# More edges looked up with matrix products in two layers of a graph network, and the first layer's scatter put between its network's products

## The chip, the cores and the metric

The kernel runs on one NeuronCore of a Trainium2 chip. Time is device microseconds from the start to the end of one execution. Five engines take part: TensorE (PE; its weight loads are listed apart as PEld), VectorE (DVE), ScalarE (ACT), GpSimd (POOL) and SyncE (SP), which here only issues transfers. Each engine works through its own program in order, and they wait for each other at semaphores.

## What is computed

Four layers of a graph network over 3125 nodes with 16 channels and 100000 edges, the edges sorted by destination. Each layer normalises the nodes and adds its result to them:

```python
edge_index = jnp.stack([src, dst])
h = jnp.maximum(_layernorm(x, axis=-1), 0.0)
x = x + _L0_gnn_ref(h, edge_index, W1, b1, W2, b2)      # network per edge, two reflections, scatter to src and dst
h = jnp.maximum(_layernorm(x, axis=-1), 0.0)
x = x + _L1_gnn_ref(h, src, dst, edge_weight)           # w * xi * xj / (5 + 0.9 xi + 0.1 xj), scatter to src
h = jnp.maximum(_layernorm(x, axis=-1), 0.0)
x = x + _L2_gnn_ref(h, edge_index, 0, Wg, W1, b1, W2, b2)  # sum over edges into dst, then a network per node
h = jnp.maximum(_layernorm(x, axis=-1), 0.0)
x = x + _L3_gnn_ref(h, edge_index, edge_attr, ...)      # 16x16 matrix per edge from its attributes, sum into dst
```

The text calls them layer 0, 1, 2 and 3, as the code's index n does.

## The kernel before

The edges stand as 128 partitions by 800 tiles. A chunk is 16 tiles (CT), so each layer has 50 chunks (CHUNKS) or 25 pairs (PAIRS); five blocks (BLOCKS) of ten chunks each are scanned at a time (`scan_block`, L1410), which turns messages to sorted destinations into running sums. Two buffers (index s) alternate between chunks.

**Where the source rows come from.** For each tile POOL issues one indirect transfer (`gather_chunks`, L611) that fetches 128 rows of the node table; `stage_indices` (L601) copies the next chunk's indices once per chunk. In layers 1, 2 and 3 the last PT[n] tiles of a chunk (4, 12 and 4) are looked up instead: SP loads the digits of their sources (`load_digits`), DVE compares them with the table's rows (`columns`, L1362), PE multiplies table and comparison (`pick`, L1831), DVE keeps the right group (`keep_high`, L1373; `keep_high3`, L1588), PE folds it into rows (`fold_unit`, L1845; `fold3`, L2037), and ACT puts them into the gather's buffer (`put_in1`, L829). Layer 0 gathers all 16 tiles.

**Layer 0, one chunk.** ACT packs the gathered rows (`pack`, L809 to L811). PE's `mlp0` turns them (L1764), writes the bias (L1769), makes four first products of 512 columns (L1776) and, after ACT's ReLUs (`hidden0`, L711), sixteen second products (L1783). ACT squares the result (`squares0`, L718), DVE's `messages0` (L1116 to L1144) makes the messages, between whose steps it builds the chunk's 16 one-hots (L1009). ACT then makes the first half of the message (`parts0`, L726), DVE the second (L1453) and the two weighted masks (`weigh`, L1027). PE scatters with 32 products of 448 columns (`scatter`, L1708), closes with `masks_used` (L1714), and goes on to `mlp0` of the chunk two ahead. So PE's order is scatter(c), mlp0(c+2), scatter(c+1), and so on, and DVE's is the message of a chunk, its masks, the next message.

**Layer 1, one chunk.** DVE builds comparison, message (L1150 to L1157), three bf16 parts (L1034 to L1037), half of the one-hots and three masks; ACT builds the other half of the one-hots (`onehots_s`, L740 and L745); PE scatters with 48 products, with the pick of the chunk two ahead in the middle and its fold behind.

## Time and profile before

| | us |
|---|---|
| three runs | 3632.6, 3635.71, 3635.21 (median 3635.21) |
| the profiled execution | 3627.63 |
| its span, first to last instruction | 3625.9 |
| busy: PE, DVE, POOL, ACT | 2763.6, 2773.4, 2442.5, 971.1 |
| mean granted TensorE clock | 0.842 of full speed |

The span falls into stages: about 236 us of preparation, layer 0 up to 1306 us, a step of the nodes, layer 1 from about 1440 to 2255 us, layer 2 to about 2680 us, a step of the nodes, layer 3 to about 3580 us and the end. No engine is busy throughout, so the shares of the whole span say little; each stage is read by itself. A timeline row gives the start, the duration, the engine, line and operation, how many instructions were merged (x), and in brackets the engine's idle time before it with what ended it. A 32-bit product stands as two records.

### The profile page before, as it was taken

How to read it: one execution, taken by the hardware profiler on the slowest of the kernel's cores; microseconds unless marked ns; L12 is line 12 of the kernel's file. 1: busy time of each engine (PE TensorE's matmuls, PEld its weight loads, DVE VectorE, ACT ScalarE, POOL GpSimd, SP SyncE). 2: the span in 40 equal slices, each digit the busy share in tenths (PEclk: the TensorE clock that was granted, in tenths of full speed). 3: DMA queues.
4: the chain of work that ended last, by engine and by line, in shares of the span. 5: the costliest groups of instructions: out<-in, count | busy, mean ns of one | idle time of the engine just before them, and what ended most of it. 6: DMA issues, size and time to landing. Idle time of an engine off the chain costs nothing. (4 is left out here: it accounts for less than half of the span.)

```text
span 3625.9 us, 51737 instructions
## 1 busy us (share of the span) xinstructions
PE 2763.6 (76%) x14742; PEld 2112.8 (58%) x14742; DVE 2773.4 (76%) x5640; ACT 971.1 (27%) x1768; POOL 2442.5 (67%) x2557
## 2 busy tenths in 40 slices
PE   5538888888988830888888888688846989888882
PEld 5426666666666620777777777444423766666661
DVE  8667777778778745988887787688853788888884
ACT  0013222232232200666565555000000212221120
POOL 0287777777777726777777786455541777777775
PEclk8558878888888965999998898899975899999996
DMA  3030010101001003111111110333320122212211
GB/s 110 9 98 8 8 22 8 22 8 22 8 8 22 8 17 106 21 21 20 20 21 18 18 18 12 82 109 108 110 67 16 37 51 37 51 35 53 51 35 24
DMA packets 148359, 137.64 MB, mean 38 GB/s; under 512 B 65313, under 2 KB 130347, under 8 KB 145122
## 3 DMA queue, kind: packets, MB, share of 16 engines
q1 hardware_dynamic: 73378, 111.38, 9.8%
q0 software_dynamic: 74944, 25.85, 7.0%
q8 instruction: 14, 0.23, 0.0%
q14 instruction: 23, 0.19, 0.0%
HBM read 107.04 MB, written 30.02 MB: 38 GB/s over the span
## 5 line engine op out<-in xcount | busy, mean ns | idle before, releaser
L611 POOL DMA_INDIRECT gat<-table,istage x2000 | 2018.2, 1009 | 618.5 <-issue 548.5
L1708 PE MATMUL p_ends<-onehot,stat_m 128*112 128x448 bf16 x4000 | 1028.5, 424 | 174.5 <-DVEq L1459 130.0
L1708 PEld LDWEIGHTS p_ends<-onehot,stat_m 128*112 128x112 bf16 (+1 forms) x4000 | 942.2, 306 | 245.8 <-issue 170.3
L1009 DVE TENSOR_SCALAR onehot<-iota_lo,lstage 128x448 bf16<-128x448 f16 x1200 | 416.7, 361 | 34.4 <-PE p_ends L1708 34.4
L611 POOL DMA_INDIRECT gat<-table2f,istage x200 | 206.7, 1033 | 152.4 <-ACT wide L854 96.6
L788 ACT ACTIVATE hid<-p_pair,b1c 128x512 f32<-128x512 f32 x200 | 126.5, 683 | 497.6 <-PE p_pair L1961 497.6
L1831 PE MATMUL p_pair<-stat_m,tabs 112*112 112x512 f16 x800 | 195.8, 389 | 62.5 <-DVE stat_m L1362 62.5
L740 ACT ACTIVATE ea<-iota_lo,lstage 128x448 f16<-128x448 f16 x200 | 122.1, 658 | 373.1 <-PE p_ends L1708 306.1
L1362 DVE TENSOR_SCALAR stat_m<-onehot,row_lo 112x1536 f16<-112x1536 f16 (+1 forms) x400 | 186.4, 517 | 41.2 <-DVE wide L1621 23.2
L1983 PE MATMUL p_pair<-w2t,hid 128*128 128x256 f32 x800 | 209.8, 408 | 7.8 <-DVEq L1610 7.7
L1776 PE MATMUL p_pair<-xt,w 128*128 128x512 f32 x400 | 207.9, 657 | 0.0
L1783 PEld LDWEIGHTS p_pair<-w,hid 128*128 128x128 f32 x1600 | 188.6, 194 | 24.1 <-issue 24.1
L1783 PE MATMUL p_pair<-w,hid 128*128 128x32 f32 x1600 | 185.0, 275 | 0.0
L1983 PEld LDWEIGHTS p_pair<-w2t,hid 128*128 128x128 f32 x800 | 155.7, 202 | 40.8 <-DVEq L1610 14.0
L1453 DVE TENSOR_TENSOR part_h<-m,part_h 128x256 f16<-128x256 f32 x50 | 62.5, 1251 | 152.6 <-ACT part_h L726 152.6
L660 POOL DMA_INDIRECT starts<-rows,first_edge x56 | 58.6, 1046 | 175.7 <-DVEq L1333 144.2
L711 ACT ACTIVATE hid<-p_pair,b1c 128x512 f32<-128x512 f32 x200 | 137.4, 687 | 127.3 <-PE p_pair L1776 127.3
L1373 DVE SCALAR_TENSOR_TENSOR prod<-onehot,row_high,p_pair 112x1024 f16<-112x1024 f16 x100 | 127.7, 1277 | 53.9 <-PE p_pair L1831 48.0
L1831 PEld LDWEIGHTS p_pair<-stat_m,tabs 112*112 112x112 f16 x800 | 97.8, 132 | 120.6 <-issue 69.6
L1831 PE MATMUL p_pair<-hid,tabs 112*112 112x512 f16 x400 | 98.1, 389 | 86.7 <-DVE hid L1362 86.7
L1027 DVE TENSOR_TENSOR stat_m<-part_b,hmask_s 128x1792 bf16<-128x1792 bf16 x150 | 162.5, 1084 | 1.7
L670 POOL DMA_INDIRECT last_rows<-running,last_edge x84 | 78.4, 933 | 116.6 <-DMA running<-wide 91.9
(295 smaller groups left out, 4580.0 us busy)
## 6 DMA issues: line engine op xcount, KB each, us to landing
onehot<-digits_t SPq DMA_DIRECT2D x100, 336.0 KB, 3.9
gat<-table,istage POOLq DMA_INDIRECT x2000, 2.4
running<-wide SPq DMA_DIRECT2D x15, 1280.0 KB, 4.7
stat_m<-starts SPq DMA_DIRECT2D x10, 1600.0 KB, 6.4
packed<-digits_t SPq DMA_DIRECT2D x50, 224.0 KB, 4.1
onehot<-digits_t SPq DMA_DIRECT2D x50, 224.0 KB, 4.1
starts<-wide SPq DMA_DIRECT2D x1, 8000.0 KB, 23.5
ea<-in_edge_attr_dram SPq DMA_DIRECT2D x50, 125.0 KB
```

Of the source, the lines that this page charges most:

```text
L611: pool.indirect_dma_start(row(s, t, d), None, table, bass.IndirectOffsetOnAxis(istage[:, s, d, t:t + 1], 0)).then_inc(landed[s], 16)
L711: nc.scalar.activation(hid[:, j, :], p_hid[j % 2][:, 0:4 * EP], ACT.Relu, bias=b1c_0[:, 0:1]).then_inc(s_hs[0], 1)
L788: nc.scalar.activation(hid[:, j, :], p_hid[j % 2][:, 0:4 * EP], ACT.Relu, bias=b1c_3[:, 0:1]).then_inc(s_hs[3], 1)
L1009: row = v.tensor_scalar(onehot_row(4, g, 0, k), iota_lo[0:EP, :], lstage[:, s, 0, t:t + 1], None, ALU.is_equal)
L1027: return v.tensor_tensor(out2.rearrange("p (h c) t -> p h c t", h=H), part.unsqueeze(1).to_broadcast((EP, H, C, CT)), mask.unsqueeze(2).to ...
L1362: last = v.tensor_scalar(oht[n][:, s, b, :], lob[n][:, s, 0, :], row_lo[:, b:b + 1], None, ALU.is_equal)
L1373: v.scalar_tensor_tensor(unit_masked(n, u, s), lob[n][:, s, 1, o * EP:(o + tiles) * EP].unsqueeze(1) .to_broadcast((NP, 2, tiles * EP)), r ...
L1708: last = te.matmul(acc, masks[:, s, q, :, g * og + k], onehot_row(ring, g, d, k), start=False, stop=False, skip_group_check=True)
L1776: te.matmul(p_hid[j % 2][:, 0:4 * EP], w1_0[:, j, :], xt[:, :, :].rearrange("p q e -> p (q e)"), start=True, stop=True).then_inc(s_hp[0], 1)
L1783: last = te.matmul(p_ab[s][0:EP, t * 2 * C:(t + 1) * 2 * C], hid[:, j, q * EP:(q + 1) * EP], w2_0[:, :], start=False, stop=True, skip_grou ...
L1831: last = te.matmul(unit_picked(n, u, s)[:, q, :], tabs[:, b, q, :], oht[n][:, s, b, o * EP:(o + tiles) * EP], start=b == 0, stop=b == B - 1)
L1983: last = te.matmul(p_w[j % banks][0:EP, u * OO:(u + 1) * OO], hid[:, j // 2, at:at + EP], w2t_3[:, :, :].rearrange("k o i -> k (o i)"), st ...
```

## The change

Layer 0 now looks up three of its 16 tiles (PT[0]) and layer 1 five instead of four (PT[1]). The gather of layer 0 issues 13 transfers for a chunk, that of layer 1 eleven. Layer 0's table has a seventeenth channel (the root), so its lookup has its own small tables and `pick0`, `keep_high0`, `fold0` and `put_in0`; the fifth tile of layer 1 is a second unit with its own pick, mask and fold.

In layer 0 the order changes on every engine. PE's `period0` scatters chunk c-2 in four groups of eight products that stand between the steps of `mlp0` of chunk c+1, along with pick and fold of chunk c+2. The four first products take only their 32 rows each (tile_position), in three banks. DVE makes the message of chunk c while it builds the second half, masks and one-hots of chunk c-1. ACT builds the one-hots of one group of four tiles (`onehots_s0`) and the copy that DVE made at L1116. The last block's scan now stands right behind the last message, before the last chunk's masks and one-hots.

SP loads the digits of layer 0 between the stores of the running sums. A few small DVE steps prepare the tables before layer 0 (`split_rows0`). Layers 2 and 3 are as before.

```diff
-PT = {1: 4, 2: 12, 3: 4}
+PT = {0: 3, 1: 5, 2: 12, 3: 4}
...
-RING = {1: 2, 2: 3, 3: 1}
+RING = {0: 1, 1: 4, 2: 3, 3: 1}
+CR = C + 1
+HR = H * CR
...
-                gather_chunks(0, table0, (0,), lambda s, t, d: gat[:, s, t, 0:R0], CT)
+                gather_chunks(0, table0, (0,), lambda s, t, d: gat[:, s, t, 0:R0], CT - PT[0])
...
+                nc.scalar.activation(ab[:, :, 0, :], both[:, :, 1, :], ACT.Copy).then_inc(s_squares, 1)
             def parts0(i2, ends_of):
...
+            def onehots_s0(s, chunk):
+                act.wait_ge(s_low[0], chunk + 1)
+                act.wait_ge(s_ohfree[0], chunk * (CT // OG) + (G_ACT + 1))
+                for j in range(2):
+                    for q in range(2):
+                        t = G_ACT * OG + 2 * j + q
+                        last = nc.scalar.activation(far[j][:, q, :], iota_lo[:, :], ACT.Abs,
+                                                    bias=lstage[:, s, 0, t:t + 1], scale=-1.0)
+                    last.then_inc(s_far0, 1)
+                    act.wait_ge(s_far0, chunk * 2 + (j + 1))
+                    for q in range(2):
+                        last = nc.scalar.activation(onehot_row(4, G_ACT, 0, 2 * j + q), far[j][:, q, :], ACT.Relu,
+                                                    bias=ones[0:EP, 0:1], scale=-1.0)
+                last.then_inc(s_ohs0, 1)
...
             def sorted_order():
+                def put_in0(s, chunk):
+                    act.wait_ge(s_folded[0], chunk + 3)
+                    act.wait_ge(s_gfree[0], chunk + 1)
+                    nc.scalar.activation(gat[:, s, CT - PT[0]:CT, 0:CR],
+                                         p_folded0.rearrange("p (t c) -> p t c", c=CR),
...
                 def pack(i, s):
-                    act.wait_ge(s_gat[0][s], (i + 1) * (CT * 16))
+                    act.wait_ge(s_gat[0][s], (i + 1) * ((CT - PT[0]) * 16))
...
+                def squares_late(s, chunk):
+                    act.wait_ge(s_mfree[0], chunk + 2)
+                    squares0(s, chunk)
+                def ahead0(i, s, chunk, behind=True, more=True):
+                    pack(i, s)
+                    hidden0(s, chunk)
+                    if behind:
+                        onehots_s0(s, chunk - 2)
+                    if more:
+                        put_in0(1 - s, chunk + 1)
+                    squares_late(s, chunk)
...
+                with act.Fori(0, PAIRS - 2) as j:
+                    parts0(2 * j + 1, (0,))
+                    ahead0(j + 1, 1, 2 * j + 3)
+                    parts0(2 * j + 2, (0,))
+                    ahead0(j + 2, 0, 2 * j + 4)
...
+                def keep_high0(s, chunk):
+                    dve.wait_ge(s_picked[0], chunk + 3)
+                    dve.wait_ge(s_folded[0], chunk + 2)
+                    v.scalar_tensor_tensor(masked0, lob[0][:, s, 1, :], high_r[:, 0:1], p_picked0,
+                                           ALU.is_equal, ALU.mult).then_inc(s_masked[0], 1)
...
+                columns(0, 0, 0, 0, range(B))
+                columns(0, 0, 1, 1, range(B))
+                keep_high0(0, 0)
+                keep_high0(1, 1)
...
+                tiles0 = {0: (0, 1), 2: (2,), 4: (3,), 6: (8,), 7: (9,), 8: (10,), 9: (11,), 10: (12,), 11: (13,), 12: (14, 15)}
...
+                def split_message(chunk):
+                    dve.wait_ge(s_p1, chunk + 1)
+                    v.tensor_tensor(part_h[:, 1, 0].rearrange("p c t -> p t c"), m[:, :, 0, :],
+                                    part_h[:, 0, 0].rearrange("p c t -> p t c"), ALU.subtract).then_inc(s_split0, 1)
+                def weigh_term(i, s, chunk, q):
+                    dve.wait_ge(s_split0, chunk + 1)
+                    dve.wait_ge(s_sfree[0], chunk + 1)
+                    last = weigh(stat_h[:, s, q], part_h[:, q, 0], i, s, 0)
+                    if q == 1:
+                        last.then_inc(s_stat[0], 1)
+                def chunk0(c, i, s, chunk, i_behind=None, more=True):
+                    behind = i_behind is not None
+                    if behind:
+                        dve.wait_ge(s_ohs0, chunk)
+                        stage_low(i_behind, 1 - s, (0,)).then_inc(s_low[0], 1)
+                    if more:
+                        columns(0, i + 1, s, chunk + 2, range(B))
+                    if behind:
+                        dve.wait_ge(s_low[0], chunk)
+                    def meanwhile(k):
+                        if behind:
+                            if k == 1:
+                                split_message(chunk - 1)
+                            if k in (3, 5):
+                                weigh_term(i_behind, 1 - s, chunk - 1, (k - 3) // 2)
+                        if more and k == 4:
+                            keep_high0(s, chunk + 2)
+                        if behind:
+                            for t in tiles0.get(k, ()):
+                                onehot_tile(0, chunk - 1, 1 - s, t)
...
+                scan_block(c.link, BLOCKS - 1)
...
+                        if k == 7 and more:
+                            keep_high(1, 1 - s, chunk + 1, 1)
...
-                te.matmul(p_ab[s][0:EP, :], ones[0:1, :], b2r_0[0:1, :, :].unsqueeze(1).to_broadcast((1, CT, 2, C)),
-                          start=True, stop=False, skip_group_check=True)
                 pe.wait_ge(s_xts[0], i2 + 1)
                 for j in range(4):
-                    if j >= 2:
-                        pe.wait_ge(s_hs[0], i2 * 4 + j - 1)
-                    te.matmul(p_hid[j % 2][:, 0:4 * EP], w1_0[:, j, :],
-                              xt[:, :, :].rearrange("p q e -> p (q e)"), start=True, stop=True).then_inc(s_hp[0], 1)
+                    if j == 2:
+                        pe.wait_ge(s_hs[0], i2 * 4 + 1)
+                    rows = slice(2 * C * j, 2 * C * (j + 1))
+                    te.matmul(p_hid0[j][:, 0:4 * EP], w1_0[rows, j, :], xt[rows, :, :].rearrange("p q e -> p (q e)"),
+                              start=True, stop=True, tile_position=(2 * C * j, 0)).then_inc(s_hp[0], 1)
+                    if j == 1:
+                        te.matmul(p_ab[s][0:EP, :], ones[64:65, :],
+                                  b2r_0[64:65, :, :].unsqueeze(1).to_broadcast((1, CT, 2, C)),
+                                  start=True, stop=False, skip_group_check=True, tile_position=(64, 0))
+                        between(1)
...
+                    if j < 3:
+                        between(2 + j)
...
+            def pick0(s, chunk):
+                pe.wait_ge(s_oht[0], chunk + 1)
+                pe.wait_ge(s_masked[0], chunk + 1)
+                pe.wait_ge(s_put_in[0], chunk + 1)
+                for k in range(2 * B):
+                    last = te.matmul(p_picked0, tabs_r[:, k % B, k // B, :], oht[0][:, s, k % B, :],
+                                     start=k == 0, stop=k == 2 * B - 1)
+                last.then_inc(s_picked[0], 1)
+            def fold0(s, chunk):
+                pe.wait_ge(s_masked[0], chunk + 2)
+                for k in range(PT[0]):
+                    last = te.matmul(p_folded0[:, k * CR:(k + 1) * CR], masked0[:, k * EP:(k + 1) * EP],
+                                     fold_r[:, :], start=True, stop=True)
+                last.then_inc(s_folded[0], 1)
+            def sorted_layer0():
+                terms = ((0, 0), (0, 1))
+                def period0(s, chunk, behind=True, last=False):
+                    def group(g):
+                        if behind:
+                            scatter_group(0, chunk - 2, s, g, OG, 4, terms, stat_h)
+                    def between(k):
+                        if k == 0 and not last:
+                            pick0(s, chunk + 2)
+                        if k in (1, 2):
+                            group(k)
+                        if k == 3:
+                            if not last:
+                                fold0(s, chunk + 2)
+                            group(3)
+                            if behind:
+                                masks_used(0)
+                    if behind:
+                        pe.wait_ge(s_stat[0], chunk - 1)
+                    group(0)
+                    mlp0(1 - s, chunk + 1, between)
...
-                                pick(1, s, chunk + 2, 0)
+                                for u in (1, 0):
+                                    pick(1, s, chunk + 2, u)
                         masks_used(1)
-                        fold_unit(1, s, chunk + 2, 0)
+                        for u in (1, 0):
+                            fold_unit(1, s, chunk + 2, u)
```

## Rows read from the trace of the kernel before

**Rows 1.** Windows: layer 0; length, busy (instructions) per engine, clock, DMA share, GB/s.

```profile
248.30:1297.40 1049.10, 907.32 (x3870) 681.51 (x3868) 824.08 (x2117) 292.24 (x488) 779.34 (x813) 0.83 0.10 13
```

**Rows 2.** Waits in layer 0, 248 to 1290 us: total, times, longest.

```profile
ACT packed L809 <- DMA gat<-table,istage: 391.3, 48, 14.4
```

**Rows 3.** Timeline of POOL, two successive chunks of layer 0.

```profile
282.16 0.31 POOL L601 COPY istage<-ends 128x32 int32 x1
...
302.58 0.29 POOL L601 COPY istage<-ends 128x32 int32 x1
```

**Rows 4.** Timeline of PE, one chunk of layer 0.

```profile
721.43 0.66 PE L1764 MATMUL p_xt<-identity,packed 128*128 128x128 f32 x4
722.01 1.12 PE L1769 MATMUL p_pair<-b2r,ones 1*128 1x512 f32 x2
723.06 3.89 PE L1776 MATMUL p_pair<-xt,w 128*128 128x512 f32 x8
726.79 3.84 PE L1783 MATMUL p_pair<-w,hid 128*128 128x32 f32 x32
732.67 8.79 PE L1708 MATMUL p_ends<-onehot,stat_m 128*112 128x448 bf16 x32 [2.05 <-DVEq L1459]
```

**Rows 5.** Timeline of DVE, the same chunk of layer 0.

```profile
713.13 0.17 DVE L1020 TENSOR_SCALAR lstage<-lo_s 128x16 f32 x1 [0.77 <-DVE stat_m L1027]
...
728.88 1.25 DVE L1453 TENSOR_TENSOR part_h<-m,part_h 128x256 f16<-128x256 f32 x1 [2.81 <-ACT part_h L726]
...
732.73 0.17 DVE L1020 TENSOR_SCALAR lstage<-lo_s 128x16 f32 x1 [0.25 <-DVE stat_m L1027]
```

**Rows 6.** Timeline of ACT, the same chunk of layer 0.

```profile
727.58 1.27 ACT L726 ACTIVATE part_h<-m 128x256 f16<-128x256 f32 x1
730.66 0.60 ACT L718 ACTIVATE prod<-p_pair 128x512 f32<-128x512 f32 x1 [1.82 <-PE p_pair L1783]
736.19 0.42 ACT L809 ACTIVATE packed<-gat 128x256 f32<-128x256 f32 x1 [4.93 <-DMA gat<-table,istage]
...
736.64 0.40 ACT L811 ACTIVATE packed<-wide 128x256 f32 x1
```

**Rows 7.** Groups of instructions, whole span: count, busy us, mean ns, idle before.

```profile
L1009 DVE TENSOR_SCALAR onehot<-iota_lo,lstage 128x448 bf16<-128x448 f16 x1200 | 416.7, 361 | 34.4 <-PE p_ends L1708 34.4
L1362 DVE TENSOR_SCALAR hid<-packed,row_lo 112x512 f16<-112x512 f16 x200 | 62.2, 371 | 17.4 <-DVE lstage L1020 10.4 <-DMA packed<-digits_t 7.0
L1588 DVE SCALAR_TENSOR_TENSOR prod<-onehot,row_high,p_ends 112x512 f32<-112x512 f16 x50 | 36.8, 736 | 6.8 <-PE p_ends L2029 6.8
L745 ACT ACTIVATE onehot<-ea,ones 128x448 bf16<-128x448 f16 x200 | 122.8, 660 | 3.3
```

**Rows 8.** Timeline of PE, layer 1: half a chunk's scatter.

```profile
1475.45 5.17 PE L1708 MATMUL p_ends<-onehot,stat_m 128*112 128x448 bf16 x24
```

**Rows 9.** Timeline of PE, layer 3: row-tiled, fold and full products.

```profile
3048.35 1.13 PE L1961 MATMUL p_pair<-xt,w1z 32*128 32x256 f32 x8
3049.41 1.08 PE L2037 MATMUL p_xt<-fold_z,prod 112*128 112x32 f32 x8
3050.33 1.97 PE L1983 MATMUL p_pair<-w2t,hid 128*128 128x256 f32 x8
```

**Rows 10.** Windows: the 4.4 us behind PE's wait of 2.05 us.

```profile
732.60:737.00 4.40, 4.33 (x12) 3.67 (x13) 3.19 (x11) 0.81 (x3) 3.47 (x4) 0.51 0.11 9
```

**Rows 11.** Timeline of DVE: start and end of layer 0.

```profile
248.33 0.42 DVE L1116 COPY ab<-p_pair 128x256 f32<-128x256 f32 x1 [11.47 <-ACT prod L718]
...
1297.80 7.20 DVE L1410 TENSOR_TENSOR_SCAN wide<-same,tail,wide  x16 [0.46 <-DVE stat_m L1027]
...
1346.01 0.62 DVE L1423 TENSOR_TENSOR na<-last_rows,has 112x448 f32<-112x448 f32 x1 [39.48 <-DMA last_rows<-running,last_edge]
```

**Rows 12.** Groups of POOL in layer 1, 1460.53 to 2234.74 us (47 chunks).

```profile
L611 POOL DMA_INDIRECT gat<-table,istage x555 | 583.6, 1051 | 162.4 <-issue 146.5 <-DMA gat<-table,istage 8.5 <-POOL istage L601 7.1
```

**Rows 13.** Waits in the same stretch of layer 1.

```profile
DVE mt L1150 <- DMA gat<-table,istage: 81.7, 42, 3.0
```

More of the change, by code:

```diff
@@ L54 @@
 SG = 2
+G_ACT = 1
 SHARED = CT // OG - SG
@@ L820, in sorted_order @@
                 act.wait_ge(s_xd, 1)
-                layer0(pack, (0,), blocks_ready=BLOCKS)
+                put_in0(0, 0)
+                put_in0(1, 1)
+                pack(0, 0)
+                hidden0(0, 0)
+                squares_late(0, 0)
+                act.wait_ge(s_xd, BLOCKS)
+                ahead0(0, 1, 1, behind=False)
+                parts0(0, (0,))
+                ahead0(1, 0, 2)
+                with act.Fori(0, PAIRS - 2) as j:
[3 more added lines that the diff above has]
+                    ahead0(j + 2, 0, 2 * j + 4)
+                parts0(CHUNKS - 3, (0,))
+                ahead0(PAIRS - 1, 1, CHUNKS - 1, more=False)
+                parts0(CHUNKS - 2, (0,))
+                onehots_s0(0, CHUNKS - 2)
+                parts0(CHUNKS - 1, (0,))
+                onehots_s0(1, CHUNKS - 1)
                 square_root(4, stat[:, 2, :], stat[:, 1, :])
@@ L1104, in nodes3, with messages0, step @@
                 dve.sem_inc(s_rows, 1)
-            def messages0(c, s, chunk, xs, xd, rs, rd, to_dst, onehot_tile=lambda t: None):
-                def step(ins, *tiles):
-                    c.link(ins, lambda: [onehot_tile(t) for t in tiles])
+            def messages0(c, s, chunk, xs, xd, rs, rd, to_dst, meanwhile=lambda k: None):
+                def step(ins, k):
+                    c.link(ins, lambda: meanwhile(k))
                 both = p_ab[s][0:EP, :].rearrange("p (t d c) -> p t d c", t=CT, d=2)
@@ L1358, in columns @@
                         dve.wait_ge(s_lob[n][s], (i + 1) * 16)
-                        dve.wait_ge(s_picked[n], (chunk + 1) * UN[n])
+                        dve.wait_ge(s_picked[n], (chunk + (2 if n == 1 else 1)) * UN[n])
                     for b in blocks:
-                        last = v.tensor_scalar(oht[n][:, s, b, :], lob[n][:, s, 0, :], row_lo[:, b:b + 1], None,
+                        last = v.tensor_scalar(oht[n][:, s, b, :], digits_of(n, s)[0:NP, 0, :], row_lo[:, b:b + 1], None,
                                                ALU.is_equal)
@@ new lines, in pair0 @@
+                def pair0(c, i, i_behind, more=True):
+                    n0 = c.n
+                    chunk0(c, i, 0, 2 * i, i_behind, more)
+                    chunk0(c, i, 1, 2 * i + 1, i, more)
+                    assert c.n - n0 == 2 * STEPS0, c.n
+                pair0(c, 0, None)
+                with dve.Fori(0, BLOCKS - 1) as o:
+                    with dve.Fori(0, BP) as k:
+                        j = o * BP + k
+                        pair0(Chain(dve, s_chain[0], o * F0 + k * (2 * STEPS0)), j + 1, j)
@@ L1463, in sorted_order @@
                     assert BP * 2 * STEPS0 + cb.n == F0
+                with dve.Fori(0, BP - 2) as k:
+                    j = k + (BLOCKS - 1) * BP
+                    pair0(Chain(dve, s_chain[0], k * (2 * STEPS0) + (BLOCKS - 1) * F0), j + 1, j)
+                pair0(c, PAIRS - 1, PAIRS - 2, more=False)
+                scan_block(c.link, BLOCKS - 1)
+                dve.wait_ge(s_ohs0, CHUNKS)
+                stage_low(PAIRS - 1, 1, (0,)).then_inc(s_low[0], 1)
+                split_message(CHUNKS - 1)
+                dve.wait_ge(s_low[0], CHUNKS)
+                for q in range(2):
+                    weigh_term(PAIRS - 1, 1, CHUNKS - 1, q)
+                for t in range(CT):
+                    if t // OG != G_ACT:
+                        onehot_tile(0, CHUNKS - 1, 1, t)
                 carried_sums(0, "carry0")
@@ L1700, in scatter_group @@
             def scatter_group(n, chunk, s, g, og, ring, terms, masks, shared=False):
-                if shared and g >= SG:
+                if n == 0 and ring == 4:
+                    if g == G_ACT:
+                        pe.wait_ge(s_ohs0, chunk + 3)
+                    else:
+                        pe.wait_ge(s_oh[0], chunk * (CT // OG - 1) + (g + (g < G_ACT)))
+                elif shared and g >= SG:
                     pe.wait_ge(s_ohs, chunk * SHARED + (2 * SHARED + g - SG + 1))
@@ new lines, in fold0 @@
+            def fold0(s, chunk):
[25 more added lines that the diff above has]
+                    mlp0(1 - s, chunk + 1, between)
+                clear()
+                pe.wait_ge(s_w, 16 * W_LOADS)
+                for s in range(2):
+                    pick0(s, s)
+                    fold0(s, s)
+                mlp0(0, 0)
+                period0(0, 0, behind=False)
+                period0(1, 1, behind=False)
+                with pe.Fori(0, PAIRS - 2) as j:
+                    period0(0, 2 * j + 2)
+                    period0(1, 2 * j + 3)
+                period0(0, CHUNKS - 2, last=True)
+                for chunk in range(CHUNKS - 3, CHUNKS):
+                    scatter(0, chunk, chunk % 2, 4, terms, stat_h)
+                clear(last=True).then_inc(s_done, 1)
@@ L1824, in pick @@
                 o, tiles = UNITS[n][u]
-                if u == 0:
+                if n == 1 or u == 0:
                     pe.wait_ge(s_oht[n], chunk + 1)
-                pe.wait_ge(s_masked[n], chunk * UN[n] + (u + 1))
+                if n == 1:
+                    pe.wait_ge(s_put_in[1], chunk + 1)
+                pe.wait_ge(s_masked[n], chunk * UN[n] + units_done(n, u))
                 for q in range(2):
```

174 lines of the change are left out of this document (114 added, 60 removed).

## The prediction

> **What bounds the kernel now.** First the windows of layer 0: in 1049.1 us POOL is busy 779, PE 907 and DVE 824, and PE runs at 0.83 of its clock [rows 1]. Busy shares leave open who sets the pace, so the waits come next: ACT's pack waits 391 us for the gather, 48 times, most of any wait there [rows 2]. POOL's timeline says why: from one index copy to the next are 20.42 us, sixteen gathers end to end, 1.276 us each [rows 3]. POOL sets the pace. The others are close behind. PE's chunk begins at 721.43 with the transposes and ends with a scatter from 732.67 to 741.46, 20.0 us, of which 2.05 are a wait for the masks [rows 4]; DVE needs 19.6 us from one staging row to the next, of which 2.81 wait for ACT and 0.25 for itself, so 16.5 of work [rows 5]. In layer 1 POOL's gathers and their gaps fill 746 of 774 us, 47 chunks of 16.47 us [rows 12], and DVE waits 81.7 us, 1.74 a chunk, for them [rows 13]. So in both layers fewer gathers help until the next engine is met, and the sum is what that engine allows.
>
> **POOL after.** Three gathers less: 20.42 - 3 x 1.276 = 16.6 us a chunk in layer 0; one less: 16.47 - 1.28 = 15.2 in layer 1 [rows 3, 12].
>
> **DVE in layer 0.** It loses four of 16 one-hots, 4 x 0.36 = 1.4 [rows 7], and the copy of 0.42 [rows 11]; it gains four comparisons of 384 columns, 4 x 0.371 x 384/512 = 1.1, and a mask of 384 columns, 0.736 x 384/512 = 0.55 [rows 7]. That is -0.2: 16.3 us. The half message and the masks now fill gaps between message steps, so the wait of 2.81 us goes. DVE alone would allow 16.3.
>
> **PE in layer 0.** Kept, from rows 4: transposes 0.58, bias 1.05, second products 3.84. Scatter: 24 products take 5.17 us where the clock is full [rows 8], so 32 take 6.9, plus 0.3 for the closing product. The 8.79 us of before stand behind the wait of 2.05 us, after which the granted clock is 0.51, about the lower level of 1.2 GHz, for 4.4 us [rows 4, 10]; with groups between the network's products that wait should go. First products: 3.73 us now (726.79 - 723.06). Row-tiled ones stand only in layer 3: four of 256 columns take 1.13 us, four full ones 1.97 [rows 9], a factor of 0.57, so 2.1 us; bounds are 1.9 (two truly at once) and 3.73 (no gain). Pick: eight products of 384 columns at 5.17/24 x 384/448 = 0.185 us, 1.5 us [rows 8]. Fold: three of the four that take 1.08 us [rows 9], 0.8. Sum 0.6 + 1.05 + 3.8 + 6.9 + 0.3 + 2.1 + 1.5 + 0.8 = 17.1 us at full clock.
>
> The row-tiled products begin and end among full ones, and in layer 3 the next full product starts 0.07 us before the tiled ones' modelled end [rows 9], so a change of mode shows no gap there. By the Trainium skill, TensorEngine Tiling (Array Packing), Key Properties, a change of tiling mode drains TensorE; here that is four changes a chunk, and if each drain cost what one of the row's eight tiled records takes (1.13/8 = 0.14 us) it would add 0.6 us a chunk and 28 us in all. The row speaks against that.
>
> **ACT in layer 0.** New are eight passes for four one-hots at 0.66, 5.3 us [rows 7], a copy of about 0.4 and a put-in of about 0.3; kept are a pack of 0.85 (736.19 to 737.04), half message 1.27, squares 0.6 [rows 6], and the turn and ReLUs that wait for PE. They stand beside PE's groups; sum below 14 us, no bound. The one-hots stand behind the ReLUs and ahead of the put-in; if they run late, the put-in, the squares and with them the ring follow, but they have about 1 us to spare.
>
> **SP and the other queues.** SP loads the digits of a chunk when the mask of the chunk two before is done, so nearly a period ahead of DVE's comparisons; a block's store of the running sums stands behind loads that are issued already, and waits for the scan only. Cost nothing; late loads would hold DVE's comparisons, the pick and PE. POOL has fewer transfers and no new wait. Bounds for both: 0 and one transfer's landing at each of five blocks, some 10 us.
>
> **The ring that I take as the pace.** Queue orders matter more than any sum. ACT squares chunk c+1 only when PE has finished its second products; behind that in ACT's queue stand the copy, the half message of chunk c and the pack of chunk c+2; PE's transposes of c+2 wait for that pack, and everything else of PE's period is queued behind them. While ACT works, 0.6 + 0.4 + 1.27 + 0.85 = 3.1 us [rows 6], PE has only group 0 of the next scatter, 1.7 us, to do. So the ring is PE's period without group 0 and with ACT's chain: 17.1 - 1.7 + 3.1 = 18.5, less about 0.1 for each of three handovers inside ACT, whose passes overlap that much: 18.2 us. PE stands idle 18.2 - 17.1 = 1.1 us in it. DVE's one-hots of the third and last group wait for PE's same groups to free their slots, but its end of message comes about 0.7 us before ACT asks for it. All at full clock; 18.2 x 50 against 20.98 x 50 now.
>
> **Start and end of layer 0.** Before, DVE was free at 236.9 and waited 11.47 us for the first squares [rows 11]; POOL had two chunks in hand, so the gathers lost nothing. Now lookups of chunks 0 and 1 come first, one behind the other through one bank: load of digits, comparisons 1.1, two picks at half clock 2 x 3, two masks 1.1, two folds at half clock 3.2, put-ins 0.6: about 12 us, then pack and network 10 to 13 (721.43 to the squares' end at 731.26 is 9.8, part of it slower without warm clock) and the load's some us: first message at about 265 instead of 248. The first message, with nothing behind it, takes about 9 us rather than a period. Each of four scans inside the loop blocks DVE for 7.2 us and two short steps [rows 11], about 7.9; PE's pick needs the comparisons behind it. Some 2 us are covered, PE's clock falls in the pause for about 2 us: 7 each, 28. At the end the scan follows the last message directly (before, masks of 3.5 us stood between), and the last three scatters and one-hots lie within the 39.48 us that DVE waits for the last rows [rows 11]; were that cover gone they would cost about 20. The small table steps on DVE before layer 0 lie in POOL's 28 row writes; uncovered 4 us. Layer 0's last scan begins at 265 + 9 + 49 x 18.2 + 28 = 1194 instead of 1297.8: **-104 us**.
>
> **Layer 1.** DVE's own work is 16.47 - 1.74 = 14.73 [rows 12, 13]. New: four comparisons by 128 columns wider, 4 x 0.093 = 0.37, and a mask of 256 columns, 0.736/2 = 0.37 [rows 7]: 15.5. Eight picks of 128 columns and two folds cost PE about 0.6, beside DVE; bounds 0 and 1. The comparisons have one buffer instead of two now, so they wait for the pick of the chunk before; message and masks are queued behind. That pick stands in the middle of the scatter two chunks back, about half a period earlier: nothing. POOL allows 15.2. With 15.6: 50 x 0.87 = **-43 us**; bounds -15 (DVE's copies hold up POOL as before) and -61.
>
> **Sum.** 3627.63 - 104 - 43 = 3481 against the profiled execution's own time, which includes 1.7 us around its span. The median of the three runs lies 7.6 us above that execution: 3488.
>
> **Rivals.** *Full overlap*: bias beside the tiled products, drains and handovers at nothing, ring at POOL's pace; 17.0 in layer 0 and 15.25 in layer 1: 265 + 9 + 833 + 20 = 1127, -171, and -61: 3403. For it: row-tiled records overlap [rows 9]. Against: ACT's chain of 3.1 us is longer than group 0.
>
> *The clock falls in every period.* PE's idle of 1.1 us in the ring is less than the 2.05 us behind which it fell to 0.51 [rows 4, 10], but not by much, and waits of semaphores lengthen it. Then 4.4 us run at half rate, 2.2 us more, ring 20.4: 265 + 9 + 1000 + 30 = 1304, +6 in layer 0, -43 in layer 1: 3598. By the Trainium skill, TensorE: Matmul & The Clock Gate, What's actually happening, the throttled state is the default and activity releases it; the rows agree, 0.51 behind an idle stretch.
>
> *Slower*: at PE's fold0 a second wait, for DVE's mask of c+2, opens in the same period, and the clock falls twice, ring 18.2 + 2 x 2.2 = 22.6 at least. 265 + 9 + 1107 + 30 = 1411, +113, with -43: about 3705. It decides from a ring of 21.1 us up, where layer 0 loses what layer 1 gains. Against: by the sums the mask is ready about 2 us before PE asks.
>
> *It doesn't do what it says*: with DVE's comparisons added, POOL's 13 gathers stretch to the old pace. That needs 1.57 us each instead of 1.276. Then layer 0's chunks gain nothing, layer 1's about 25, and the later start takes 17 of it: about 3630, within 0.2%.
>
> **How the numbers follow.** Forecast 0.52, full overlap 0.18, clock 0.20, slower 0.07, stretched gathers 0.03. The forecast's own range is 3440 to 3545 (ring 17.3 to 19.2). For 8 in 10 the range takes in most of full overlap and clock: 3415 to 3595. A change below 0.2% (7 us) is about what measuring this kernel can't tell from none. Faster 0.90, same 0.03, slower 0.07.
>
> **What would show it.** Transposes (L1764's successor) 18.2 us apart in layer 0, with about 1.1 us of PE idle ahead of them that ends with ACT's pack; ACT's wait for the gather gone; granted clock above 0.9 there; first message near 265, last scan near 1194 us; in layer 1 a period near 15.6 with DVE's wait for the gather under 0.5 us; tiled first products in about 2.1 us. Wrong would make it: a clock of 0.83 or less in layer 0, a second wait in PE's period, or gathers above 1.4 us.

## The result, and the profile after

The changed kernel takes 3475.31 us (median of 4 runs, 3465.81 to 3477.55) against 3635.46 us beside it: a ratio of 0.956, 95% interval 0.954 to 0.957. The forecast was 3488 us. Its profiled execution took 3477.18 us (span 3475.4), 150.5 us less than that of before. Three marks divide these: the last scan of layer 0 begins at 1212.44 instead of 1297.80 us (-85.4; forecast -104), from there to layer 1's first message it takes 1.3 us more, layer 1's 49 periods between its first and last message take 743.6 instead of 808.6 us (-65.0; forecast -43), and the rest is 1.4 us shorter. So the total came out near, with both layers off in opposite directions, by 18 and 22 us. Timeline of DVE, start and end of layer 0 (as [rows 11]):

```profile
268.04 0.42 DVE L1226 TENSOR_TENSOR prod<-p_pair,packed 128x256 f32<-128x256 f32 x1 [16.39 <-ACT ab L767]
...
1212.44 7.18 DVE L1554 TENSOR_TENSOR_SCAN wide<-same,tail,wide 128x160 f32<-128x160 f32 x16
...
1261.61 0.62 DVE L1567 TENSOR_TENSOR na<-last_rows,has 112x448 f32<-112x448 f32 x1 [34.36 <-DMA last_rows<-running,last_edge]
```

Windows of the changed kernel, layer 0 from its first message to its last scan (the first row, as [rows 1]), then layer 1; columns as in [rows 1]:

```profile
268.04:1212.44 944.40, 837.53 (x4528) 679.77 (x4529) 797.70 (x2089) 520.94 (x980) 666.11 (x659) 0.92 0.13 21
1358.31:2101.89 743.58, 675.65 (x3628) 604.42 (x3627) 694.55 (x1369) 465.07 (x824) 576.39 (x575) 0.94 0.17 24
```

The clock rose from 0.83 to 0.92, ACT's 391 us of waiting for the gather [rows 2] have no row any more, and DVE's wait for the gather in layer 1 [rows 13] is gone as well. Timeline of PE, one period of layer 0 (it answers to [rows 4]):

```profile
808.93 0.66 PE L1975 MATMUL p_xt<-identity,packed 128*128 128x128 f32 x4 [1.02 <-ACT packed L885]
809.42 1.47 PE L2012 MATMUL p_ends<-stat_m,tabs 112*119 112x384 f16 x8
810.82 0.70 PE L1987 MATMUL p_pair<-xt,w 32*128 32x512 f32 x2
810.83 0.69 PE L1990 MATMUL p_pair<-b2r,ones 1*128 1x512 f32 x1
811.35 0.59 PE L1987 MATMUL p_pair<-xt,w 32*128 32x512 f32 x2
811.36 0.59 PE L1990 MATMUL p_pair<-b2r,ones 1*128 1x512 f32 x1
811.88 2.03 PE L1919 MATMUL p_ends<-onehot,stat_m 128*112 128x448 bf16 x8
813.84 0.69 PE L1987 MATMUL p_e<-xt,w 32*128 32x512 f32 x1
...
823.17 2.00 PE L1919 MATMUL p_ends<-onehot,stat_m 128*112 128x448 bf16 x8
826.19 0.66 PE L1975 MATMUL p_xt<-identity,packed 128*128 128x128 f32 x4 [1.02 <-ACT packed L885]
```

From transposes to transposes are 17.26 us, with 1.02 us of idle that ends with ACT's pack: the ring that the forecast drew, 0.94 us shorter. The bias (L1990) shares its 1.06 us with two tiled products. ACT in the same stretch (as [rows 6]) shows the other side, from the end of PE's second products to the pack's last pass:

```profile
823.43 0.60 ACT L766 ACTIVATE prod<-p_pair 128x512 f32<-128x512 f32 x1 [2.32 <-PE p_pair L1999]
823.93 0.38 ACT L767 ACTIVATE ab<-p_pair 128x256 f32<-128x256 f32 x1
824.19 1.32 ACT L774 ACTIVATE part_h<-m 128x256 f16<-128x256 f32 x1
825.02 0.70 ACT L883 ACTIVATE packed<-gat 128x256 f32<-128x256 f32 x1
825.61 0.22 ACT L884 ACTIVATE rs<-gat 128x16 f32<-128x16 f32 x1
825.72 0.41 ACT L885 ACTIVATE packed<-wide 128x256 f32 x1
```

POOL, between two index copies (as [rows 3]; most of its gathers take 0.94 to 0.97 us and are left out):

```profile
808.14 0.23 POOL L648 COPY istage<-ends 128x32 int32 x1
...
813.56 1.54 POOL L658 DMA_INDIRECT gat<-table,istage  x1 [0.30 <-issue]
815.41 1.71 POOL L658 DMA_INDIRECT gat<-table,istage  x1 [0.30 <-issue]
...
826.08 0.23 POOL L648 COPY istage<-ends 128x32 int32 x1
```

17.94 us for 13 gathers, not 16.6: POOL is slower than the ring. It falls behind by 0.7 us a chunk, lives on its chunks in hand, and catches up where everything else stands still: at the scans. What happens there, SP's queue, DVE and PE at the second scan:

```profile
675.42 0.38 SPq L507 DMA_DIRECT2D running<-wide  x1
676.21 1.65 SPq L524 DMA_DIRECT2D stat_m<-digits_t  x2
```

```profile
667.56 7.19 DVE L1554 TENSOR_TENSOR_SCAN wide<-same,tail,wide  x16
...
683.58 1.01 DVE L1470 TENSOR_SCALAR stat_m<-stat_m,row_lo 112x384 f16<-112x384 f16 x4 [7.26 <-DMA stat_m<-digits_t]
```

```profile
670.29 0.66 PE L1975 MATMUL p_xt<-identity,packed 128*128 128x128 f32 x4 [1.07 <-ACT packed L885]
684.65 2.82 PE L2012 MATMUL p_ends<-stat_m,tabs 112*119 112x384 f16 x8 [13.70 <-DVE stat_m L1470]
```

The digits that DVE compares right behind the scan are issued behind the store of the running sums, which waits for that scan. They land 7.3 us late (6.4 to 7.1 us at the other scans), and PE, whose pick needs the comparisons, stands still 13.7 us. The granted clock falls in that pause to 0.50, the lower level, and stays there while PE goes on, for 8, 9, 20 and 31 us of its work at the four scans. Windows, the longest of these stretches with the end of its pause, columns as in [rows 1]:

```profile
1061.00:1097.00 36.00, 27.84 (x89) 20.37 (x89) 18.11 (x51) 10.05 (x19) 15.74 (x16) 0.50 0.23 56
```

From each of the four scans inside layer 0 to the next scan are 189.65, 190.43, 194.87 and (the last block, eight periods) 159.58 us; ten periods would be 172.6, eight 138.1, so a scan costs 17 to 22 us, not 7.

### The profile page after: what moved, and what is told of

Read it like the earlier page. It is cut to its first block and busy times, and to the rows that moved or that the text cites. A ratio compares the mean times of both kernels' runs of the same rounds, so it can differ in the third digit from the quotient of the medians.

```text
span 3475.4 us, 55173 instructions
## 1 busy us (share of the span) xinstructions
PE 2711.2 (78%) x15942; PEld 2139.3 (62%) x15942; DVE 2780.3 (80%) x5714; ACT 1203.6 (35%) x2268; POOL 2278.2 (66%) x2358
## 3 DMA queue, kind: packets, MB, share of 16 engines
q1 hardware_dynamic: 85628, 123.39, 12.3%
## 5 line engine op out<-in xcount | busy, mean ns | idle before, releaser
L658 POOL DMA_INDIRECT gat<-table,istage x1800 | 1867.0, 1037 | 618.2 <-issue 489.6
L1919 PE MATMUL p_ends<-onehot,stat_m 128*112 128x448 bf16 x4000 | 973.4, 398 | 43.7 <-DVEq L1719 33.0
L1919 PEld LDWEIGHTS p_ends<-onehot,stat_m 128*112 128x112 bf16 (+1 forms) x4000 | 889.5, 305 | 108.8 <-issue 83.1
L1119 DVE TENSOR_SCALAR onehot<-iota_lo,lstage 128x448 bf16<-128x448 f16 x1000 | 357.4, 370 | 94.2 <-PE p_ends L1919 92.9
L853 ACT ACTIVATE hid<-p_pair,b1c 128x512 f32<-128x512 f32 x200 | 126.5, 684 | 490.7 <-PE p_pair L2249 490.7
L1999 PEld LDWEIGHTS p_pair<-w,hid 128*128 128x128 f32 x1600 | 209.1, 204 | 51.6 <-issue 51.4
L1999 PE MATMUL p_pair<-w,hid 128*128 128x32 f32 x1600 | 215.5, 286 | 0.0
L2012 PE MATMUL p_ends<-stat_m,tabs 112*119 112x384 f16 x400 | 84.7, 361 | 145.3 <-DVE stat_m L1470 144.8
L2012 PEld LDWEIGHTS p_ends<-stat_m,tabs 112*119 112x119 f16 x400 | 57.5, 148 | 159.2 <-issue 92.8
L758 ACT ACTIVATE hid<-p_pair,b1c 128x512 f32<-128x512 f32 x150 | 97.2, 682 | 155.7 <-PE p_pair L1987 155.7
L2317 PE MATMUL p_ends<-stat_m,tabs 112*112 112x512 f16 x400 | 105.3, 410 | 52.3 <-DVE stat_m L1470 52.1
```

Of the source, the lines that this page charges most:

```text
L658: pool.indirect_dma_start(row(s, t, d), None, table, bass.IndirectOffsetOnAxis(istage[:, s, d, t:t + 1], 0)).then_inc(landed[s], 16)
L853: nc.scalar.activation(hid[:, j, :], p_hid[j % 2][:, 0:4 * EP], ACT.Relu, bias=b1c_3[:, 0:1]).then_inc(s_hs[3], 1)
L1119: row = v.tensor_scalar(onehot_row(4, g, 0, k), iota_lo[0:EP, :], lstage[:, s, 0, t:t + 1], None, ALU.is_equal)
L1919: last = te.matmul(acc, masks[:, s, q, :, g * og + k], onehot_row(ring, g, d, k), start=False, stop=False, skip_group_check=True)
L1999: last = te.matmul(p_ab[s][0:EP, t * 2 * C:(t + 1) * 2 * C], hid[:, j, q * EP:(q + 1) * EP], w2_0[:, :], start=False, stop=True, skip_grou ...
L2012: last = te.matmul(p_picked0, tabs_r[:, k % B, k // B, :], oht[0][:, s, k % B, :], start=k == 0, stop=k == 2 * B - 1)
```

## Experiments

The first question was whether the ring and SP's queue are what the rows suggest. Four kernels:

**Early digits.** The load for one more pair goes ahead of the store:

```diff
                     load_digits(0, o * BP + (BP + 1))
+                    load_digits(0, o * BP + (BP + 2))
                     store_running(0, o)
-                    with sp.Fori(2, BP + 1) as k:
+                    with sp.Fori(3, BP + 1) as k:
```

> The digits of the pair after next are issued ahead of the store of the running sums instead of behind it. Theory of SP's queue: after each of the four scans inside layer 0 DVE's comparisons wait 6.4 to 7.3 us for digits whose load is issued only after the store, and PE stands still 12.9 to 13.7 us. With the load ahead of the store DVE's wait is gone, PE's pause falls to about 6 us, and the spacing of the scans from 190 to about 183 us: 4 x 7 = 28 us, 3475 - 28 = 3447 us. Theory that the comparisons are late for another reason, the scan itself or the store's traffic: the wait after the scan stays and the time is 3475 us, within 5.

Measured: 3457.09 us, ratio 0.951 (0.948 to 0.954). DVE's wait is gone, PE's pause is half as long. Its DVE behind the second scan, then PE:

```profile
668.84 0.17 DVE L1132 TENSOR_SCALAR lstage<-lo_s 128x16 f32 x1 [0.99 <-DVE tail L1559]
669.05 1.19 DVE L1472 TENSOR_SCALAR stat_m<-stat_m,row_lo 112x384 f16<-112x384 f16 x4
```

```profile
670.29 2.82 PE L2014 MATMUL p_ends<-stat_m,tabs 112*119 112x384 f16 x8 [6.59 <-DVE stat_m L1472]
```

The scans stand 183.72, 191.74, 183.64 and (last block) 149.68 us apart: three blocks are 5.9, 11.2 and 9.9 us shorter than in the changed kernel, where 7 were expected, and one is 1.3 us longer. Behind its scan the clock stood at 0.50 for 34 us (667 to 701 us), two periods, where it was 20 us (673 to 693) in the changed kernel. SP's queue is shown as a cause; the clock takes part of the gain back.

**Pack first.** ACT packs chunk c+2 ahead of the half message of chunk c:

```diff
+                        act.wait_ge(s_msg, chunk - 1)
                     pack(i, s)
+                        parts0(chunk - 2, (0,))
                     hidden0(s, chunk)
...
-                    parts0(2 * j + 1, (0,))
                     ahead0(j + 1, 1, 2 * j + 3)
-                    parts0(2 * j + 2, (0,))
```

> ACT packs chunk c+2 before it makes the half message of chunk c, no longer behind it. Theory of the ring: the half message of 0.8 us leaves the ring, the transposes come 16.4 us apart instead of 17.26 and PE's idle of 1.02 us ahead of them shrinks to about 0.2. POOL, which needs 17.9 us a chunk, then uses up its chunks in hand and ACT's wait for the gather comes back: the scans stand about 183 us apart instead of 190, time about 3447 us; were POOL no limit, 3475 - 48 x 0.85 = 3434 us. Theory that DVE's message sets the pace instead: the period stays 17.26 and the time 3475 us, since the half message is only moved.

Measured: 3429.28 us, 0.944 (0.942 to 0.947). Timeline of PE, the transposes alone, and a wait of ACT in layer 0:

```profile
733.79 0.66 PE L1975 MATMUL p_xt<-identity,packed 128*128 128x128 f32 x4
749.95 0.66 PE L1975 MATMUL p_xt<-identity,packed 128*128 128x128 f32 x4
...
817.10 0.86 PE L1975 MATMUL p_xt<-identity,packed 128*128 128x128 f32 x4 [1.92 <-ACT packed L885]
```

```profile
ACT packed L883 <- DMA gat<-table,istage: 14.9, 10, 3.0
```

The period is 16.16 us with no idle at all: PE is the bound. Some seven such periods behind a scan the chunks in hand are used up, and PE waits for a pack that waits for the gather. The scans stand 182.5, 184.2 and 181.2 us apart, as POOL's 17.9 us say.

**Both at once.** 

> Both edits at once. Theory that POOL comes next: ten chunks cost POOL ten times 17.9 us, so the scans cannot come closer than about 180 us; 3475 - 4 x 10 - 5 = 3430 us, and ACT waits for the gather. Theory that POOL has room (16.6 us a chunk, as predicted): the gains add, blocks of 164 + 11 = 175 us, about 3405 us, with no wait for the gather.

Measured: 3424.12 us, 0.942 (0.940 to 0.944), scans 180.9, 183.6 and 181.0 us apart, ACT waiting 17 times and 25.6 us for the gather. The gains don't add: POOL comes next.

**Layer 1 with four tiles again** (PT[1] = 4, one unit, as before). 

> Layer 1 looks up four tiles as before, layer 0 stays changed. It divides the gain: by the traces layer 1's 49 periods took 808.6 us before and 743.6 after, so 3475 + 65 = 3540 us with POOL's period of 16.5 back. By the prediction's share of 43 us for layer 1: 3518 us. If layer 1 gained from layer 0's new order instead of from the fifth tile: 3475 us.

Measured: 3554.05 us, 0.978 (0.975 to 0.980). Layer 1's 49 periods take 806.9 us, so the fifth tile is worth 63; another 10 us lie in layer 0, whose last scan begins at 1222.42 with the same code: two of its spacings of scans are over 197 us here (198.7 and 197.9).

The next pair takes PE's tiling back. **Full rows:**

```diff
-  te.matmul(p_hid0[j][:, 0:4 * EP], w1_0[rows, j, :], xt[rows, :, :]..., tile_position=(2 * C * j, 0))
+  te.matmul(p_hid0[j][:, 0:4 * EP], w1_0[:, j, :], xt[:, :, :]...)
```

> The changed kernel, with the four first products again over all 128 rows (zeros in the other 96), so neither two of them nor the bias can run beside another. Theory of the ring, PE's sum on it: the products take 3.73 us as before the change instead of 2.1, and the bias 1.05 by itself: period 17.26 + 1.6 + 1.05 = 19.9 us, 3475 + 49 x 2.65 = 3605 us. If only the products grow and the bias still runs beside something: 18.9 us, 3553 us. Theory that POOL or DVE sets the pace of layer 0: the 1.02 us of PE's idle and more take it up, at most 18 us a period, 3510 us.

Measured: 3559.48 us, 0.979 (0.976 to 0.982); period 19.43 us, PE's idle still 1.02. The four products take 3.52 us instead of 2.11, the bias 1.05 alone. Of that 2.46 the period grew by 2.17.

**Full bias:** row 0 and no tile position for the bias alone. 

> The changed kernel, with the bias product as before the change (row 0 of the array, no tile position) behind the first two tiled products. If the miss of 0.94 us in the predicted period (18.2 against 17.26) is the bias that hides beside the tiled products, it stands alone again for 1.05 us: period 18.3 us, 3475 + 51 = 3526 us. If the miss lies elsewhere, in the products or the handovers: 17.3 us and 3475 us.

Measured: 3524.03 us, 0.970 (0.967 to 0.972), period 18.10 us. PE:

```profile
802.62 1.13 PE L1987 MATMUL p_pair<-xt,w 32*128 32x512 f32 x4
803.58 1.02 PE L1990 MATMUL p_pair<-b2r,ones 1*128 1x512 f32 x2
804.53 2.03 PE L1919 MATMUL p_ends<-onehot,stat_m 128*112 128x448 bf16 x8
```

Two tiled products in 0.96 us, then the bias for 0.95. With it the period is 0.1 us from the forecast's 18.2, so this is most of that miss.

**Pack twice** asks whether a longer idle brings the clock down:

```diff
+        again = sb("again", [EP, CT, C])
...
                     nc.scalar.activation(packed[:, s, :, 0, :], gat[:, s, :, 0:C], ACT.Copy)
+                    nc.scalar.activation(again[:, :, :], gat[:, s, :, 0:C], ACT.Copy)
```

> The changed kernel, with the first pass of ACT's pack made a second time, into a buffer that nobody reads: 0.6 us more of ACT on the ring. Theory of the ring: period 17.26 + 0.6 = 17.86 us, PE's idle ahead of the transposes 1.6 us, 3475 + 49 x 0.6 = 3504 us. Rival, the clock: with the longer idle the granted clock falls behind it in each period, 2.2 us more: 20.1 us, 3610 us. Rival, DVE or POOL as the pace: 17.26 us and 3475 us.

Measured: 3495.70 us, 0.962 (0.960 to 0.965). The period is 17.56 us, idle 1.32: the pass cost 0.3, not 0.6, for it takes 0.40 us and overlaps its neighbour by 0.1 (it starts at 590.39, the next at 590.69). Up to the last chunk the period stays within 0.04 us of that between the scans, so the clock does not fall there. In the last chunk, which has no pick, a second idle of 0.78 us follows on the one of 1.32, and the clock falls to 0.50 (at 1195). The ring holds, and the clock rival falls for the steady period.

The next three ask why POOL's gathers grew. **Without digit loads:** 

> The kernel of the two edits at once, without the loads of layer 0's digits after the first pair (this part is left out, SP only counts). It tells why POOL's gathers stretch: two a chunk take 1.5 and 1.7 us instead of 0.95, while DVE multiplies the masks and while the load of digits is issued. Theory of the load: without it the gathers take 0.95 to 1.0 us each, POOL needs 16.7 us a chunk, ACT's wait for the gather goes and the scans stand 175 us apart, about 3400 us. Theory of DVE's masks: the long gathers stay, POOL needs 17.9 us a chunk and the scans stand 180 us apart, 3424 us.

Measured: 3419.98 us, 0.941 (0.938 to 0.944): 117 of 571 gathers stay long (over 1.15 us each, between 300 and 1100 us, here and below), ACT still waits 26.9 us for them. The load isn't the cause.

**Masks together**, on top of early digits and pack first:

```diff
-                            if k in (3, 5):
-                                weigh_term(i_behind, 1 - s, chunk - 1, (k - 3) // 2)
+                            if k == 5:
+                                for q in range(2):
+                                    weigh_term(i_behind, 1 - s, chunk - 1, q)
```

> The kernel of the two edits at once, with DVE's two mask products of layer 0 side by side again, as before the change, instead of 0.9 us apart with short steps and the digits' mask between them. Nothing is left out. In layer 0 of the kernel before 20 of 266 gathers took over 1.15 us, in the changed one a fifth of them, nearly all beside these products. Theory that the order of DVE's steps stretches the gathers: two long ones a chunk become one or none, POOL's 17.9 us a chunk falls by 0.7 to 1.3, the scans stand about 176 us apart instead of 181 and the time is about 3405 us. Theory that the mask products stretch gathers wherever they stand, or that it is something else: the share of long gathers stays, 3424 us.

Measured: 3399.01 us (3398.11 to 3399.28), 0.936 (0.934 to 0.937). Long gathers fall from 121 of 573 to 66 of 588, ACT's wait for them is gone, and PE is not idle between scans once the clock has risen at the start; DVE, busy 136.46 of 140 us, is close behind. Windows, a stretch without a scan:

```profile
500.00:640.00 140.00, 140.00 (x811) 117.02 (x810) 136.46 (x355) 92.23 (x177) 108.50 (x116) 1.00 0.16 20
```

So the place of DVE's mask products decides how many of POOL's gathers stretch. Timeline of DVE in the changed kernel, the two products beside the two long gathers shown above (813.56 and 815.41):

```profile
813.27 1.03 DVE L1137 TENSOR_TENSOR stat_m<-part_h,hmask_s 128x1792 f16<-128x1792 f16 x1
815.22 1.08 DVE L1137 TENSOR_TENSOR stat_m<-part_h,hmask_s 128x1792 f16<-128x1792 f16 x1
```

By the Trainium skill, SBUF — State Buffer, SBUF: two separate sides, a VectorE instruction with two SBUF inputs and a GpSimd operation that reads SBUF share a port pair, which one of them holds for a whole instruction while the other waits. The trace agrees in that 80 of the changed kernel's 103 long gathers overlap one of these products, which have two inputs (part_h and hmask_s); 23 do not. Side by side the products meet fewer gathers: 71 overlap one, 39 of them long, where with both edits alone 118 did, 88 of them long. Why the share that stretches falls too, from 75 to 55 in a hundred, no row tells; that stays open.

**Masks together alone**, in the changed kernel: 

> The changed kernel with DVE's two mask products of layer 0 side by side, and nothing else. With them POOL's gathers grow shorter (17.9 to some 16.8 us a chunk). Theory that in the changed kernel POOL's 17.9 us are hidden, since two chunks in hand and the four pauses at the scans make up for 0.7 us a chunk: ring and time stay, 17.26 us a period, 3475 us, within 6. Theory that the gathers hold it up as well: about 3450 us, as the masks gave 25 us where ACT packs first.

Measured: 3478.60 us, 0.958 (0.956 to 0.961), period 17.26 as before: 43 of 542 gathers are long instead of 103 of 541, and nothing is gained. In the changed kernel POOL's excess is indeed hidden.

**Fewer one-hots in layer 1:** 

> The changed kernel without DVE's four one-hots of layer 1's second group (this part is left out, PE multiplies with what stands in the buffer): DVE has 1.45 us less in each of layer 1's chunks. Theory that DVE alone sets layer 1's pace of 15.2 us: period 13.75 us, 3475 - 71 = 3404 us. Theory that POOL stands close behind (eleven gathers and their gaps, 15.0 us): the period falls by 0.2 to 0.5 us, DVE waits about 1 us a chunk for the gather, 3450 to 3465 us. Theory that ACT or PE is the pace: 15.2 us and 3475 us.

Measured: 3459.90 us, 0.952 (0.950 to 0.956). Layer 1's 49 periods take 721.1 us, 14.72 each instead of 15.17, and DVE waits for the gather again (12.3 us, 16 times). So DVE sets the pace of layer 1, and POOL is next, less than half a us behind. Of the 1.45 us left out only about 0.7 is seen, 0.45 in the period and 0.25 in these waits: a one-hot behind a cast had cost nothing, for the step after the cast begins 0.73 us behind the cast's start with it (1361.96 to 1362.69, changed kernel) and without it (1385.22 to 1385.95).

**Scan in quarters**, on top of masks together: each scan of 16 columns becomes four of four, behind four successive chunks, and the digits of one more pair are loaded ahead of the store. 

> The kernel with early digits, pack first and masks together (3399 us; its scans stand 173.5, 173.8 and 182.8 us apart, that is 12, 12 and 21 us more than ten periods of 16.16), with each scan inside layer 0 cut into four quarters of 1.8 us behind four successive chunks. Theory that most of a scan's price is the clock, which falls in PE's pause of 6 us and stays at half for 8 to 30 us: pauses of 1 to 2 us don't bring it down, a block costs 161.6 + 4 x 1.1 = 166 us, 3399 - 8 - 8 - 17 - 10 = about 3356 us. Theory that DVE's 7.2 us are the price and the clock only shows them: 161.6 + 7.2 + some = 170 us, 3380 us. Rival: the clock falls behind each quarter: 3430 us or more.

Measured: 3394.62 us, 0.933 (0.931 to 0.936), no different from masks together by the intervals. The periods tell why. From each first quarter to the next are 181.2, 175.8 and 167.3 us. The last is near the 166 expected. In the first the clock fell behind a pause of 1.83 us, in the second behind pauses of 2.13 and 2.00 us, the last of which stands ahead of the next quarter and not behind one; it did not fall behind others of 1.92, 2.03 and 2.06. PE at two such pauses, and the windows behind them:

```profile
503.47 1.51 PE L2037 MATMUL p_ends<-stat_m,tabs 112*119 112x384 f16 x8 [1.83 <-DVE stat_m L1472]
...
860.82 1.51 PE L2037 MATMUL p_ends<-stat_m,tabs 112*119 112x384 f16 x8 [1.92 <-DVE stat_m L1472]
```

```profile
504.00:528.00 24.00, 24.00 (x83) 17.80 (x81) 15.31 (x40) 8.18 (x15) 18.58 (x21) 0.52 0.25 45
860.00:877.00 17.00, 16.18 (x93) 13.42 (x94) 16.97 (x48) 9.44 (x19) 13.48 (x14) 1.00 0.33 96
```

So neither theory was right as it stood: where the clock stays up, DVE's 7.2 us cost 5.7 (167.3 - 161.6), and the rest of the other two goes with its fall, which cutting the scan up avoids only in part.

## Why the prediction was right or wrong

**The ring: right, mis-sized mainly by one term.** Who waits for whom, in which order, and PE's idle (1.02 us; forecast 1.1) are as drawn; pack first, pack twice and full bias move the period the way the ring says. "18.2 us" failed on the bias, priced at 1.05 us in PE's sum, which runs beside the row-tiled products; the prediction had that only in the rival of full overlap, whose other half, a period at POOL's pace, did not come. The rest of the sum erred both ways: the scatter takes 7.7 us instead of 6.9 (four groups of 1.83 to 2.00), second products 3.5 instead of 3.84, transposes, pick and fold together 0.3 less. The tiled products are exact (2.11 against 2.1). ACT's chain took 3.0 us instead of 2.8 with its overlaps, and the ring adds up as drawn: 16.24 - 2.00 + 3.02 = 17.26. DVE's "16.5 of work" before holds 0.51 us of waiting for PE (at 715.93), which changes nothing, as DVE was not the bound.

**The drain of the tiling mode: the row was right.** From the first tiled pass to the second are 0.53 us, from the second to the full products behind it 0.53 again (810.82, 811.35, 811.88): leaving the mode costs nothing that shows. The rule of the Trainium skill that the prediction cites (TensorEngine Tiling (Array Packing), Key Properties) has no visible price in this kernel.

**SP's queue: wrong.** "a block's store of the running sums stands behind loads that are issued already, and waits for the scan only. Cost nothing": one load is, the next is not, and it is the one that the comparisons behind the scan need. The prediction named who would suffer ("late loads would hold DVE's comparisons, the pick and PE") and stopped there. Its bound of some 10 us was too small: early digits gained about 16 us by the ratios, whose intervals touch, and 21 between the profiled executions.

**The scans: "7 each, 28" was wrong,** the largest miss. They cost 17 to 22 us each, 79 in all: 7.2 of DVE, 6.4 to 7.3 of digits, and PE at the lower clock for 8 to 31 us of its work and not "about 2 us". Before, a scan cost 6 to 10 us (spacings of 210.4 to 214.6 us against ten times the 20.42 of [rows 3]).

**First message and end: right.** 268.04 against 265; the last rows' wait is 34.4 us and still covers the last scatters. Two first periods of 19.6 us at the lower clock (4.7 us) were not in the sum, nor were some 6 us that the marks leave around the first and last message. Terms of layer 0: scans +51, periods 49 x -0.94 = -46, the rest +14; together the 18 us by which the last scan came late.

**POOL: "16.6 us" was wrong,** 17.9 measured; the 1.276 us of a gather were carried over though DVE's work beside it changed. It cost nothing here (masks alone), and about 23 us by the ratios as soon as the ring was shorter (masks together). The rival of stretched gathers named the mechanism with a point of 1.57 us; it came to 1.38 (17.94/13).

**Layer 1: the direction right, 22 us too small.** The period is 15.17 us, not 15.6: DVE's four comparisons grew by 0.12 us for 128 columns each (1.15 to 1.27), where 0.37 had been taken in proportion to the columns. The mask took 0.47 us, of which the next step covers 0.1, so 0.37 was right for it. Another 0.1 was put on between "15.5" and "15.6" without a row, and the last 0.1 of the miss is not explained. DVE is the bound, as said; POOL, with less of DVE beside it, allows 14.7 and not only 15.2.

**The clock rival** (0.20) did not come about: 1.02 and 1.32 us of idle in each period leave the clock at 1.00 between scans. It came about at the scans and in the last chunk, where in the changed kernel too it fell, behind a wait of 2.09 us (at 1207.19). The slower rival's second wait, at `fold0`, has no row: in the period above PE is idle once.

**The total: luck in part.** Inside layer 0 scans of +51 us and periods of -46 nearly cancelled, and the 18 us by which layer 0 gained less than forecast met the 22 by which layer 1 gained more.

## What to carry to other kernels

Follow each queue through its rare events, not only through the steady period: a store that waits for a scan holds up every load issued behind it. The four scans came out 51 us dearer than forecast, more than the whole error of the period, and one load moved ahead of the store gave some 16 to 21 of them back. When a step is moved, price again what runs beside it on a shared resource (POOL's gathers beside DVE's products), even if it is not the bound yet, for it is the next one. And read a total that comes out right with suspicion: here two misses of about 50 us cancelled within one layer.

## What the runs showed of the hardware

- A single-row product of 512 columns, given a tile position, ran within the time of two other row-tiled products: three in 1.06 us, where without a tile position it took 0.95 us by itself behind two in 0.96.
- The granted clock fell to 0.50 behind some pauses of TensorE and not behind others of the same length (scan in quarters: 1.83, 2.00 and 2.13 us: yes; 1.92, 2.03 and 2.06 us: no). Idle of 1.02 and 1.32 us in every steady period never brought it down; 1.32 us and soon after 0.78 us did so once. Once down it stayed there while the profile shows TensorE busy without a gap: a clock of 0.52 over 24 us, 24.00 us busy. By the Trainium skill, TensorE: Matmul & The Clock Gate, What's actually happening, activity releases the throttle. Here it did, but at the changed kernel's scans only after 8 to 31 us of TensorE's work, and with early digits the same code lost 11 us at one scan and 19 at the next. What decides between them stays open.
- Gathers of 0.94 us grew to 1.5 and 1.7 us beside two products of DVE that stand 0.9 us apart, and about half as many were long when these stood side by side (66 of 588 against 121 of 573).
